# Attention scores as three products of rounded high and low parts instead of one float32 product

## The diff under test

The scores become q_lo * k_hi + q_hi * k_hi + q_hi * k_lo, where hi is the value rounded to the type float32r and lo the rest. ScalarE writes the high part of the queries (as it wrote the queries before); VectorE then subtracts it from the PSUM bank for the low part. The same is done once for the keys, of which GpSimd now spreads both parts. There is one buffer of query parts instead of two of queries. The second query matmul of the first chunk goes to bank 4 instead of waiting for bank 5. Bank 5 is released after a query by VectorE's subtraction instead of ScalarE's copy. The moments of the second chunk move behind the first two shifts, and the keys' blocks of the second batch ahead of a power on GpSimd. The keys' blocks lie in other places of SBUF.

```diff
-        q_t = sb_first("q_t", [P, CB, KD, CHUNK])
+        q_parts = sb_first("q_parts", [P, 2, KD, CHUNK], F32R)
...
+        def query_bank(c, m):
+            return ps[:, 4] if (c, m) == (0, 1) else ps_head
...
                 for m in range(KD):
-                    nc.gpsimd.tensor_tensor(
-                        k_blk[b][:, m].rearrange("p (h k) -> p h k", k=KEYS),
...
+                    for part, keys in enumerate((k_hi, k_lo)):
+                        if part == 1:
+                            pool.wait_ge(k_lo_ready, m + 1)
+                        nc.gpsimd.tensor_tensor(
+                            k_blk[b][part][:, m].rearrange("p (h k) -> p h k", k=KEYS),
...
             blocks(0)
+            blocks(1)
             power(1)
-            blocks(1)
...
             def queries(c, m):
                 act.wait_ge(q_done, c * KD + m + 1)
-                nc.scalar.activation(q_t[:, c % CB, m], ps_head, ACT.Identity, bias=bq4[:, m:m + 1]).then_inc(q_ready, 1)
+                nc.scalar.activation(q_parts[:, 0, m], query_bank(c, m), ACT.Identity, bias=bq4[:, m:m + 1]).then_inc(q_hi_ready, 1)
...
+            def query_rest(c, m):
+
+                dve.wait_ge(q_hi_ready, c * KD + m + 1)
+                nc.vector.scalar_tensor_tensor(q_parts[:, 1, m], query_bank(c, m), bq4[:, m:m + 1], q_parts[:, 0, m].bitcast(F32),
+                                               ALU.add, ALU.subtract).then_inc(q_lo_ready, 1)
...
+            dve.wait_ge(setup_ready, 7)
+            for m in range(KD):
+                nc.vector.scalar_tensor_tensor(k_lo[:, m], ps[:, 7, m * P:(m + 1) * P], bias_t[:, KD + m:KD + m + 1], k_hi[:, m],
+                                               ALU.add, ALU.subtract).then_inc(k_lo_ready, 1)
...
-            moments(1)
+            for m in range(KD):
+                query_rest(0, m)
             shift(0)
             shift(1)
+            moments(1)
...
+                if i == 3 and alive(c + 1):
+                    query_rest(c + 1, 1)
                 if t + 1 < TILES:
                     shift(2 * t + 3)
...
                 if i == 2 and alive(c - 1):
                     ffn_norm(c - 1)
+                if i == 2 and alive(c + 1):
+                    query_rest(c + 1, 0)
...
             def early_w1(k, c, i):
...
-                    pe.wait_ge(q_ready, (c + 1) * KD + (1 if i == 2 else KD))
+                    pe.wait_ge(q_lo_ready, (c + 1) * KD + (1 if i == 2 else KD))
...
             def scores(h):
...
-                pe.wait_ge(q_ready, c * KD + m + 1)
-                pe.wait_ge(blocks_ready, b * (KD + 2) + KD)
+                pe.wait_ge(q_lo_ready, c * KD + m + 1)
+                pe.wait_ge(blocks_ready, b * BLOCK_STEPS + 2 * (m + 1))
...
-                last = nc.tensor.matmul(bank, q_t[:, c % CB, m, i * P:(i + 1) * P], k_blk[b][:, m], start=True, stop=not masked)
+                q_hi, q_lo = (q_parts[:, part, m, i * P:(i + 1) * P] for part in range(2))
+                nc.tensor.matmul(bank, q_lo, k_blk[b][0][:, m], start=True, stop=False)
+                nc.tensor.matmul(bank, q_hi, k_blk[b][0][:, m], start=False, stop=False)
+                last = nc.tensor.matmul(bank, q_hi, k_blk[b][1][:, m], start=False, stop=not masked)
```

More of the change, by code:

```diff
@@ L121, in sb_first @@
             return reused.enter_context(nc.sbuf_tensor(name, shape, dt))
-        sb_first("first_experts", [P, EXPERTS - 3, 2, KD, MT * P])
+        sb_first("first_experts", [P, EXPERTS - 4, 2, KD, MT * P])
+        k_blk1_hi = sb_first("k_blk1_hi", [P, KD, HALF_HEADS * KEYS], F32R)
+        sb_first("between_keys", [P, KD, CHUNK])
+        k_blk1_lo = sb_first("k_blk1_lo", [P, 2 * KD, HALF_HEADS * KEYS], F32R)[:, 0:KD]
         setup_rows = sb_first("setup_rows", [P, 2048])
         xn = sb_first("xn", [P, CT, D])
-        q_t = sb_first("q_t", [P, CB, KD, CHUNK])
         x_head = sb_first("x_head", [P, KD, CHUNK])
+        q_parts = sb_first("q_parts", [P, 2, KD, CHUNK], F32R)
         w1_copy = sb_first("w1_copy", [P, 2, 512])
@@ L132, in gated_attention_moe_kernel @@
         probs_t = sb_first("probs_t", [P, 2, PAIRS, P])
-        k_blk2 = sb_first("k_blk2", [P, KD, HALF_HEADS * KEYS])
+        k_blk2 = sb_first("k_blk2", [P, KD, HALF_HEADS * KEYS], F32R)
         wkv_t = sb_first("wkv_t", [P, 2, KD * D])
@@ L148, in gated_attention_moe_kernel @@
         bv_b = setup_rows[:, D:2 * D]
-        k_t = setup_rows[:, 2 * D:2 * D + KD * BATCH * KEYS].rearrange("p (m k) -> p m k", m=KD)
+        k_hi, k_lo = (setup_rows[:, n * D:n * D + KD * BATCH * KEYS].rearrange("p (m k) -> p m k", m=KD) for n in (2, 3))
         fwo_rows = setup_rows[:, 1024:2048].rearrange("p (o n) -> p o n", o=2)
@@ L175, in gated_attention_moe_kernel @@
         v_all = sb("v_all", [P, BATCH, D])
+        with nc.sbuf_tensor("k_blk2_lo", [P, KD, HALF_HEADS * KEYS], F32R) as k_blk2_lo:
+            pass
         k_wide = sb("k_wide", [P, KD * HALF_HEADS * KEYS])
-        k_blk1 = k_wide[:, 0:KD * HALF_HEADS * KEYS].rearrange("p (m n) -> p m n", m=KD)
+        k_blk = ((k_blk1_hi[:], k_blk1_lo), (k_blk2[:], k_blk2_lo[:]))
         ffn_rows = [xm[:, 0], xm[:, 1], xm[:, 0], xm[:, 1]]
@@ L183, in gated_attention_moe_kernel @@
         xs = [bo_wide[:], v_blk1[:].rearrange("p g n -> p (g n)")[:, 0:ROW]]
-        k_blk, v_blk = (k_blk1, k_blk2[:]), (v_blk1[:], v_blk2)
+        v_blk = (v_blk1[:], v_blk2)
         fbo_b = sb("fbo_b", [P, D])
@@ L283, in gated_attention_moe_kernel @@
         w1_loaded = [sem(f"w1_loaded{s}") for s in range(3)]
+        k_lo_ready = sem("k_lo_ready")
         blocks_ready = sem("blocks_ready")
@@ L292, in gated_attention_moe_kernel @@
         q_done = sem("q_done")
-        q_ready = sem("q_ready")
+        q_hi_ready = sem("q_hi_ready")
+        q_lo_ready = sem("q_lo_ready")
         scores_done = sem("scores_done")
@@ L355, in gated_attention_moe_kernel @@
         SETUP_GROUPS = 12
+        BLOCK_STEPS = 2 * KD + 2
         CONSTS = 15
@@ L384, in _ @@
             sp.wait_ge(setup_done, SETUP_GROUPS - 1)
-            sp.wait_ge(blocks_ready, 2 * (KD + 2))
+            sp.wait_ge(blocks_ready, 2 * BLOCK_STEPS)
             load_w1(2)
@@ L488, in blocks @@
                 for m in range(KD):
-                    nc.gpsimd.tensor_tensor(
-                        k_blk[b][:, m].rearrange("p (h k) -> p h k", k=KEYS),
-                        k_t[:, m, b * KEYS:(b + 1) * KEYS].unsqueeze(1).to_broadcast([P, HALF_HEADS, KEYS]),
-                        head_rows[:].unsqueeze(2).to_broadcast([P, HALF_HEADS, KEYS]), ALU.mult).then_inc(blocks_ready, 1)
+                    for part, keys in enumerate((k_hi, k_lo)):
[3 more added lines that the diff above has]
+                            k_blk[b][part][:, m].rearrange("p (h k) -> p h k", k=KEYS),
+                            keys[:, m, b * KEYS:(b + 1) * KEYS].unsqueeze(1).to_broadcast([P, HALF_HEADS, KEYS]),
+                            head_rows[:].unsqueeze(2).to_broadcast([P, HALF_HEADS, KEYS]), ALU.mult).then_inc(blocks_ready, 1)
                 pool.wait_ge(v_ready, 1)
@@ L614, in _ @@
             for m in range(KD):
-                last = nc.scalar.activation(k_t[:, m], ps[:, 7, m * P:(m + 1) * P], ACT.Identity,
+                last = nc.scalar.activation(k_hi[:, m].bitcast(F32R), ps[:, 7, m * P:(m + 1) * P], ACT.Identity,
                                             bias=bias_t[:, KD + m:KD + m + 1])
@@ L1268, in head_input @@
                 if (c, m) == (1, 0):
-                    pe.wait_ge(q_ready, KD)
+                    pe.wait_ge(q_lo_ready, KD)
                 elif c > 1 and m == 0:
@@ L1368, in queries @@
                     pe.wait_ge(w1_copied, (W1_MIDDLE[c - 1, 2] if m > 0 else W1_END[c - 1, 1]) + 1)
-                elif m > 0:
-                    pe.wait_ge(q_ready, m)
                 for d in range(KD):
-                    last = nc.tensor.matmul(ps_head, wq_t[:, d, m * P:(m + 1) * P], x_head[:, d],
+                    last = nc.tensor.matmul(query_bank(c, m), wq_t[:, d, m * P:(m + 1) * P], x_head[:, d],
                                             start=(d == 0), stop=(d == KD - 1))
@@ L1381, in scores @@
                     pe.wait_ge(shifted, h - 2)
-                pe.wait_ge(q_ready, c * KD + m + 1)
-                pe.wait_ge(blocks_ready, b * (KD + 2) + KD)
+                elif h == 2:
+                    pe.wait_ge(q_lo_ready, KD)
+                pe.wait_ge(q_lo_ready, c * KD + m + 1)
+                pe.wait_ge(blocks_ready, b * BLOCK_STEPS + 2 * (m + 1))
                 masked = t % TB == 0
                 bank = ps[:, SCORE_BANKS[h % 3]]
-                last = nc.tensor.matmul(bank, q_t[:, c % CB, m, i * P:(i + 1) * P], k_blk[b][:, m], start=True, stop=not masked)
+                q_hi, q_lo = (q_parts[:, part, m, i * P:(i + 1) * P] for part in range(2))
+                nc.tensor.matmul(bank, q_lo, k_blk[b][0][:, m], start=True, stop=False)
```

(6 more changed lines are left out.)

## The program it belongs to

```python
def attention(query, key, Wq, bq, Wk, bk, ...):         # 16 heads of 16, 64 keys in each batch
    Q = (query @ Wq.T + bq).reshape(B, Sq, 16, 16).transpose(0, 2, 1, 3)
    K = (key @ Wk.T + bk).reshape(B, Sk, 16, 16).transpose(0, 2, 1, 3)
    scores = jnp.einsum('bhqd,bhkd->bhqk', Q, K) / 4
    scores = jnp.where(causal, scores, -jnp.inf)
    ...                                                 # softmax, times V, out projection

x = x + jnp.tanh(g_xattn[0]) * attention(_layernorm(x), ctx_1024, ...)
x = x + jnp.tanh(g_ffn[0]) * experts(_layernorm(x), ...)    # top 2 of 8 experts
```

## Where the time went without the edit

| | before |
|---|---|
| median of three runs | 356.18 us |
| the profiled execution | 354.73 us |
| its span | 353.0 us |
| TensorE matmuls busy | 312.8 us (89%) |
| VectorE busy | 228.8 us (65%) |
| ScalarE busy | 144.8 us (41%) |
| GpSimd busy | 132.0 us (37%) |
| mean granted TensorE clock | 0.961 |

### Its profile

How to read it: one execution, slowest core, us unless ns; L and a number is a source line. 1 busy time by engine, 2 the same in 40 slices (tenths; PEclk the granted TensorE clock), 3 DMA queues, 4 the chain that set the end, 5 groups by cost and what they waited for, 6 DMA issues and landing times. The chain is left out here.

```text
span 353.0 us, 6332 instructions
## 1 busy us (share of the span) xinstructions
PE 312.8 (89%) x1642; PEld 243.2 (69%) x1643; DVE 228.8 (65%) x684; ACT 144.8 (41%) x274; POOL 132.0 (37%) x149
## 2 busy tenths in 40 slices
PE   2987999999999998596999998799999999099996
PEld 2645767768866876495777676578778788078775
DVE  2179688896995789977458575544555554157663
ACT  3444665666576364565222521323333332022221
POOL 5360244843264477271177247423333332100000
PEclk9999999999999999688799999999999999769999
DMA  5693030300030051231144346543332341488861
GB/s 171 183 372 114 0 98 23 119 2 0 3 119 2 0 192 51 82 138 55 58 166 149 99 147 231 179 134 112 118 111 92 118 134 35 132 300 235 262 201 60
DMA packets 28815, 42.31 MB, mean 120 GB/s; under 512 B 3499, under 2 KB 23415, under 8 KB 28792
## 3 DMA queue, kind: packets, MB, share of 16 engines
q1 hardware_dynamic: 19712, 25.29, 23.4%
q0 software_dynamic: 4656, 12.66, 10.3%
q10 hardware_dynamic: 4424, 4.08, 3.4%
HBM read 26.21 MB, written 17.65 MB: 124 GB/s over the span
## 5 line engine op out<-in xcount | busy, mean ns | idle before, releaser
L1564 PE MATMUL ps<-w_parts,xs_hi 128*128 x312 | 95.2, 409 | 4.6 <-issue 2.6
L1564 PEld LDWEIGHTS ps<-w_parts,xs_hi 128*128 128x128 f32 x312 | 57.1, 191 | 18.3 <-issue 7.4
L514 POOL TENSOR_TENSOR w_parts<-w_copy,w_parts 128x512 fp32r<-128x512 f32 x24 | 33.2, 1385 | 63.0 <-ACT w_copy L643 63.0
L1564 PE MATMUL ps<-w_parts,xs_lo 128*128 x156 | 49.4, 398 | 0.0
L752 ACT ACTIVATE sig<-ps 128x512 f32<-128x512 f32 x39 | 23.3, 598 | 43.9 <-PE ps L1564 43.9
L522 POOL DMA_INDIRECT routed_x<-xm,place_id x32 | 33.5, 1047 | 9.3 <-issue 8.7
L563 POOL DMA_INDIRECT routed_g<-k_wide,return_id x20 | 19.4, 971 | 45.3 <-DVE return_id L1153 44.0
L1564 PEld LDWEIGHTS ps<-w_parts,xs_lo 128*128 128x128 f32 x156 | 29.9, 192 | 6.6
L746 ACT ACTIVATE xs_hi<-ps 128x256 fp32r<-128x256 f32 x39 | 15.0, 384 | 46.5 <-PE ps L1554 42.0
L1620 PE MATMUL ps<-fwo_t,sig 128*128 128x256 f32 x128 | 31.9, 395 | 0.0
L563 POOL DMA_INDIRECT routed_g<-qo_t,return_id x19 | 18.7, 982 | 35.1 <-DVE return_id L1153 34.0
(11 more groups left out here) (208 smaller groups left out, 539.3 us busy)
## 6 DMA issues: line engine op xcount, KB each, us to landing
w_rows<-routed_g SPq DMA_DIRECT2D x16, 512.0 KB, 4.9
w_rows<-in_L_ffn_W SPq DMA_DIRECT2D x7, 1024.0 KB, 5.6
bo_wide<-routed_x SPq DMA_DIRECT2D x20, 130.0 KB
v_blk<-routed_x SPq DMA_DIRECT2D x19, 130.0 KB
x_all<-in_x SPq DMA_DIRECT2D x4, 512.0 KB, 7.7
out<-qo_t ACTq DMA_DIRECT2D x16, 128.0 KB, 3.6
routed_x<-w_rows ACTq DMA_DIRECT2D x8, 130.0 KB, 2.7
setup_rows<-in_L_ffn_W SPq DMA_DIRECT2D x1, 1024.0 KB, 5.5
```

The source lines that it names most:

```text
L514: nc.gpsimd.tensor_tensor(w1_lo[:, e, m, cols], w1_copy[:, k % 2], w1_hi[:, e, m, cols].bitcast(F32), ALU.subtract).then_inc(w1_lo_ready, 1)
L1564: last = nc.tensor.matmul(bank, xpart[:, s, d], wpart[:, bass.ds(e, 1), d, w].rearrange("p o n -> p (o n)"), start=(k == 0 and d == 0), st ...
```

## A guess before measuring

It took TensorE to set the pace in attention, VectorE close behind. Score products saved 5.4 us, the start 0.7, waits at chunk changes and first low parts cost 4.0: about 2 us less, 354 us, range 349 to 359.5.

## Timing with the edit

The kernel now needs 1.4% more time.

The kernel with the change takes 361.79 us (median of four runs, 359.75 to 362.57), against 355.93 us for the kernel before (median of four, 355.58 to 358.53): 1.0141 times as long, with a 95% interval of 1.0087 to 1.0196. The forecast was 354 us with a range of 349 to 359.5.

A forecast was written before the change was run, and what follows sets the result against it.

The forecast's parts named there:

- The saving on TensorE: Attention scores: three rounded products replace one float32 product, 0.68 us against some 0.85, saving 5.4 us over 32 scores.
- the price of 0.23 us: Attention scores: each product of rounded parts costs about 0.23 us, from four that took 1.07 us.
- TensorE sets the pace: Attention stage: TensorE is the limit, busy 21.20, 21.86 and 20.67 of 22 us, with VectorE not far behind.
- The start: Start of the kernel: about 0.7 us gained from the free bank and shifts ahead of the moments.
- The wait at a change of chunk: TensorE waits for a low part some 1.5 us behind ScalarE's copy; three changes of chunk give back about 3.5 us.
- VectorE's eight subtractions at 0.7 us: Attention stage: eight added 128x512 subtractions on VectorE, estimated at 0.7 us each, 1.4 us a chunk.
- VectorE would be about full: Attention stage: VectorE rises from 19.2 to about 20.6 us in 22 and can hold back part of the gain.
- the strongest way to a slower kernel: Attention: VectorE becomes the limit, TensorE's waits grow and its clock falls, giving 361 us; slower by over 1% had 0.21.
- Behind the attention stage: Experts and combination: they keep their work, with no term in the sum.

## Afterwards

### Why the prediction was wrong

The prediction was 2 us less; the kernel became 5.9 us slower (361.79 us against 355.93). The main cause, as the two traces show it, is new waiting of TensorE, and a lower clock behind one of the waits; it is not added work. One part is the wait for VectorE's subtraction at each change of chunk: 3.92 us of idle time in four waits, and 3.63 us between the tiles that hold them. The other part is the start, where the kernel loses 3.87 us from the first tile to the third. Of these, 1.71 us are lost before the second tile's transposes, behind a VectorE operation that ends no earlier than before, and 2.16 us behind them, with TensorE's granted clock at 0.50 after 3.26 us of idle time. Since the first tile was 1.61 us ahead, 2.26 us of lag are left. Only this addition over the tiles is measured; that the two parts would be given back by undoing what brings them was not shown on the chip.

- **The saving on TensorE was put at 0.17 us for each of 32 score products, 5.4 us in all. This step failed, in size and in place.** The three rounded products take 0.78 us from the first start to the next instruction, not 0.68, against 0.86 us for the float32 product. The first of the three holds the engine for 0.31 us, where the price of 0.23 us was taken from the middle of a row of rounded products. That leaves 2.6 us. Of this, the tiles behind the start show little: 0.35 us in the steps without a new wait, and 0.29 us in the four with one (3.92 - 3.63). Between the sixth and seventh tiles both kernels take exactly 6.97 us: there the transposes of W1 rows behind the scores wait for ScalarE's copy of the transposed input, and that copy does not depend on the scores; TensorE waits 0.53 us for it instead of 0.36. In the profile before TensorE was busy 21.86 of 22 us, and that was read as "TensorE sets the pace". But the two records of a float32 product take 1.02 us and the next instruction can start after 0.86 us, so they cover up to 0.16 us of a wait behind them, and what held back the tiles was in part the copies between TensorE's instructions.
- **The start was put at 0.7 us of gain, from a free PSUM bank and from the first shifts (row maximum and subtraction) ahead of the second chunk's moments (the layer norm's means and variances); this step failed too.** The gain is there at the first tile, 1.61 us. It is lost before the second: VectorE's fold, a subtraction of 128x2040 on the W1 rows, ends at 29.18 us in the kernel after and at 29.08 in the kernel before, although it starts 0.62 us earlier. It ends 2.14 and 2.15 us behind an addition of GpSimd, and that addition started no earlier because GpSimd was idle for 1.27 us until VectorE had the moments, which the change had moved behind the shifts. The earlier products of TensorE then only lengthened its idle time in front of the second tile's transposes, from 1.38 to 3.26 us. Its granted clock in the stretch from 32 to 36 us was 1.00 before and 0.50 after, and eight transposes took 1.97 us instead of 1.09. By the Trainium skill's page "TensorE: Matmul & The Clock Gate", section "What's actually happening", the clock has two levels and falls to 1.2 GHz after idle time; the trace agrees, with 0.50 behind 3.26 us of idle time, and 1.00 in the kernel before behind 1.38 us.
- **The wait at a change of chunk was seen, and its size was nearly right.** The prediction had the second low part some 1.5 us behind ScalarE's copy, and about 4 us for all with the first low parts. The queries' low part comes 1.65 us behind the copy (51.96 against 50.31 us), TensorE waits 1.57 us, and the four steps cost 3.63 us.
- **VectorE's eight subtractions at 0.7 us were priced nearly right**: they take 0.74 to 0.75 us. That VectorE would be about full did not come: it is busy 17.8 to 18.6 us of 22 from 53 to 141 us, where 20.6 were forecast.
- **As the strongest way to a slower kernel the prediction named 361 us, with VectorE as the limit and TensorE's clock falling in the middle of the attention stage.** The time is near the one measured, but that is luck: the clock fell at the start, and VectorE is not the limit.
- Behind the attention stage the prediction expected no difference; 1.0 us is lost there. Once, TensorE waits 0.60 us for a load of routed tokens, and two tiles that were 3.00 us apart are 4.76 us apart; the combination gives 1.1 us back. Why the load came late stays open, and so does how much of the 3.87 us at the start returns if the idle time does not.

### What to carry to other kernels

A faster operation is worth what the chain through it gives back: compare how far apart two tiles are, and look for the copy or the wait that ends last, before a saving per instruction is multiplied by their number. When a buffer's release is moved from one engine to another, price what that engine has in its queue at that moment, here 1.4 us of row maximum and subtraction, or of layer norm, in front of a subtraction of 0.74 us. Before work is moved back in an engine's order, look at who waits for it: here the moments moved back on VectorE kept GpSimd idle for 1.27 us, and with it the operation that the next tile waited for. Work brought forward ahead of a wait whose end does not move only lengthens the idle time, here by 1.88 us, and the granted clock behind it was 0.50 instead of 1.00.

### What the runs showed of the hardware

- At a granted clock of 1.00, the first rounded product behind float32 work has a start-to-start time of 0.31 us, the ones behind it 0.23 to 0.24 us, so a row of three takes 0.78 us and not 3 x 0.23.
- VectorE and GpSimd slow each other, and in these traces it is the one that starts later that takes longer. The timeline of the kernel after has the W1 subtraction of GpSimd, 1.28 us at the median, and the copy of 128x8 elements on VectorE, 0.18 us at the median:

```profile
46.56 2.27 DVE L1075 TENSOR_TENSOR setup_rows<-setup_rows 128x2040 f32<-128x2040 f32 x1
...
47.56 2.40 POOL L529 TENSOR_TENSOR w_parts<-w_copy,w_parts 128x512 fp32r<-128x512 f32 x1 [4.40 <-ACT w_copy L658]
...
48.87 1.12 DVE L1078 COPY setup_rows<-b_t 128x8 f32<-128x8 f32 x1
```

VectorE's subtraction of 128x2040 takes its usual 2.27 us here, though GpSimd starts beside it. GpSimd's subtraction needs 1.13 us more from its end, and the copy that starts beside GpSimd ends at 49.99 us, with GpSimd's end at 49.96. The other way round, the subtraction of 128x2040 that started beside GpSimd's addition took 3.83 us in the kernel after and 3.11 in the kernel before. From the end of that addition, 27.04 and 26.93 us, it needed 2.14 and 2.15 us more, so it had got hardly anywhere until then. The Trainium skill's page "VectorE: DVE Perf Modes", section "Two Vector instructions with no wait between them", says that a vector operation reads a second SBUF tensor through an interface that it shares with GpSimd. The durations of the 128x2040 subtraction, which reads two SBUF tensors, agree with that, and neither trace tests it.
